# A factorization machine on one core: the high weights and their remainder made in two halves of the rows

**Trace summary.** How to read it: one execution, slowest core, us unless ns; L and a number is a source line. 1 busy time by engine, 2 the same in 40 slices (tenths; PEclk the granted TensorE clock), 3 DMA queues, 4 the chain that set the end, 5 groups by cost and what they waited for, 6 DMA issues and landing times.

```text
span 199.5 us, 3219 instructions
## 1 busy us (share of the span) xinstructions
PE 69.0 (35%) x1264; PEld 58.2 (29%) x1264; DVE 109.0 (55%) x94; ACT 1.7 (1%) x3; POOL 0.2 (0%) x4
## 2 busy tenths in 40 slices
PE   0000137304720571067006600760175027437373
PEld 0000026203610461056005500640154026325263
DVE  0699379108900990198029603950494059367795
ACT  2000000000000000000000000000000000000000
POOL 0000000000000000000000000000000000000000
DMA  6999999999999999999999999999999999999991
GB/s 224 472 420 447 460 460 420 434 499 434 420 420 420 420 420 420 420 420 420 460 486 420 420 460 486 420 420 420 420 420 420 420 463 392 433 420 420 394 408 41
DMA packets 2593, 83.31 MB, mean 418 GB/s; under 512 B 416, under 2 KB 672, under 8 KB 928
## 3 DMA queue, kind: packets, MB, share of 16 engines
q1 hardware_dynamic: 2592, 83.30, 97.0%
HBM read 83.30 MB, written 0.00 MB: 417 GB/s over the span
## 4 chain that ended last, share of the span: by engine, by line
DMA 76%; DVE 11%; PE 5%; issue 3%; DVEq 2%; SPq 1%
DMA x_ring<-x_all 76%; DVE masks L127 10%; PE acc L197 5%; SPq L107 1%; DVEq L127 1%; DVEq L147 1%; DVE sums L175 0%; DVEq L144 0%; SPq L111 0%; SPq L98 0%; DVE mask_last L167 0%; SPq L94 0%; DVE y L183 0%; DVE sums L180 0%
## 5 line engine op out<-in xcount | busy, mean ns | idle before, releaser
L127 DVE TENSOR_SCALAR masks<-x_ring 128x2048 bf16 (+1 forms) x78 | 91.5, 1217 | 81.7 <-DMA x_ring<-x_all 80.4
L197 PE MATMUL acc<-weights,masks 128*128 (+1 forms) x1240 | 67.6, 222 | 105.6 <-DVE masks L127 105.6
L197 PEld LDWEIGHTS acc<-weights,masks 128*128 128x128 bf16 x1240 | 57.2, 120 | 116.0 <-issue 115.7
L208 PE MATMUL acc<-weights,ones 1*128 1x51 bf16 x8 | 0.5, 217 | 21.9 <-DVE weights L139 21.9
L208 PEld LDWEIGHTS acc<-weights,ones 1*128 1x128 bf16 x8 | 0.4, 112 | 21.9 <-DVE weights L139 21.9
L132 DVE TENSOR_TENSOR left<-raw 128x2528 f32<-128x2528 f32 x1 | 2.8, 2795 | 5.6 <-DMA raw<-w_all 5.6
L137 DVE TENSOR_TENSOR left<-raw,weights 128x2686 f32<-128x2686 f32 x1 | 3.0, 2958 | 0.0
L139 DVE TENSOR_TENSOR weights<-left,weights 128x2686 bf16<-128x2686 f32 x1 | 3.0, 2957 | 0.0
L133 DVE TENSOR_REDUCE emb_sq<-left 128x158 f32<-128x2528 f32 x1 | 2.8, 2786 | 0.0
L191 ACT ACTIVATE sums<-sums 128x64 f32<-128x64 f32 x1 | 0.3, 256 | 194.3 <-DVE sums L175 194.3
L138 DVE CAST weights<-left 128x2686 bf16<-128x2686 f32 x1 | 1.6, 1566 | 0.0
(11 more groups left out here) (7 smaller groups left out, 1.0 us busy)
## 6 DMA issues: line engine op xcount, KB each, us to landing
x_ring<-x_all SPq DMA_DIRECT2D x1, 6272.0 KB, 24.2
x_ring<-x_all SPq DMA_DIRECT2D x1, 4096.0 KB, 14.6
x_ring<-x_all SPq DMA_DIRECT2D x1, 2048.0 KB, 19.1
raw<-w_all SPq DMA_DIRECT2D x1, 1343.0 KB, 5.8
x_ring<-x_all SPq DMA_DIRECT2D x1, 1024.0 KB, 21.1
x_ring<-x_all SPq DMA_DIRECT2D x1, 512.0 KB, 21.9
x_ring<-x_all SPq DMA_DIRECT2D x1, 256.0 KB, 22.1
x_ring<-x_all SPq DMA_DIRECT2D x1, 192.0 KB, 22.0
```

The costliest lines, as they stand in the source:

```text
L127: return nc.vector.tensor_scalar(masks[m][:, cols], x, 0.0, None, ALU.is_gt)
L197: last = nc.tensor.matmul(acc[:, j, 0:PARTS * COLS], mask[:, j * P:(j + 1) * P], w, start=False, stop=stop)
```

**Old kernel.**

| what | value |
|---|---|
| time, median of three runs | 201.21 us |
| profiled execution: its own time | 200.83 us |
| profiled execution: its span | 199.5 us |
| DVE busy | 109.0 us (55%) |
| PE busy | 69.0 us (35%) |
| DMA queue of the loads | 83.30 MB, 97.0% of 16 engines' span |
| chain that ended last: DMA | 76% |
| chain that ended last: DVE | 11% |
| DVE's idle time before the masks, released by DMA | 80.4 us of 81.7 us |

**Task.**

```python
B, F, D = (1024, 20000, 16)
mask = (x > 0).astype(emb_w.dtype)
ev = mask @ emb_w
rowsq = jnp.sum(emb_w * emb_w, axis=1)
sum_sq = mask @ rowsq
second = 0.5 * (jnp.sum(ev * ev, axis=-1) - sum_sq)
linear = g_bias + mask @ bias_w
y = linear + second[:, None]
```

**Change tried.** Two steps of the preparation, the copy that rounds the fp32 rows to the high part and the subtraction that leaves the remainder, are each done for rows 0 to 78 and then for rows 79 to 157. The order is copy, subtract, copy, subtract, each step behind a wait for the step before, so the preparation has nine steps instead of seven, and PE waits for nine.

```diff
-PREP_STEPS = 7
+PREP_STEPS = 9
...
             high, mid, low = (weights[:, :, part, :] for part in range(PARTS))
-            done(nc.vector.tensor_copy(high, raw[:, :, :]))
-            done(nc.vector.tensor_tensor(left[:, :, :], raw[:, :, :], high, ALU.subtract))
+            for r0, r1 in ((0, ROWS // 2), (ROWS // 2, ROWS)):
+                done(nc.vector.tensor_copy(high[:, r0:r1, :], raw[:, r0:r1, :]))
+                done(nc.vector.tensor_tensor(left[:, r0:r1, :], raw[:, r0:r1, :], high[:, r0:r1, :],
+                                             ALU.subtract))
             done(nc.vector.tensor_copy(mid, left[:, :, :]))
             done(nc.vector.tensor_tensor(low, left[:, :, :], mid, ALU.subtract))
```

**Effect.** Change in run time: -0.26%.

The changed kernel takes 200.53 us (median, 200.29 to 200.73) and the kernel before 201.06 us (200.82 to 201.29) in the same comparison. The ratio is 0.9974, with a 95% interval of 0.9963 to 0.9985: faster by 0.26%, about 0.53 us.

A forecast was written before the change was run, and what follows sets the result against it. The prediction took the loads to bound the kernel; 0.46 us more preparation would vanish in VectorE's idle time, so the sum for the end was 0. It forecast 201.2 us, range 200.9 to 201.6 us, with 0.91 for no change.

The forecast's parts named there:

- the sum for the end is 0: End of the kernel: added preparation only shrinks VectorE's 4.36 us idle time before the first mask, so the end moves 0.
- a way to a slower kernel: Loops or tail: added instructions shift code, VectorE starts late after the last load, perhaps 0.6 us, 201.8 us; chance of slower 0.05.
- The preparation's price: Preparation: two added instructions and waits cost 2 x (0.19 + 0.04) = 0.46 us, ending near 22.3 instead of 21.9 us.
- The prediction's fallback: Preparation: all four halves at half speed add 4.52 us; first masks about 0.6 us late, nearly 10 us of slack behind.
- The loads set the pace: Where the change acts: loads, not weight preparation, bound the kernel; the last-ending chain runs from 1.63 us through loads alone.

**Why the prediction was wrong.**

**The main cause.** The kernel became 0.53 us faster (201.06 to 200.53 us, ratio 0.9974) because the change puts two more instructions into VectorE's stream (96 instead of 94), ahead of what it does after the last mask. The fetch of one 8 KB packet of instructions then starts 0.37 us before the final 4 KB store is issued instead of 0.60 us after it, and the last of the store's 16 semaphore increments, for which the program's end waits, is no longer 0.48 us late. It is not the halves: with two one-element VectorE memsets in their place and copy and subtraction whole, the kernel took 200.31 us against 200.95 us (0.9971); with the halves kept and two other VectorE instructions taken out (which leaves out the quadratic correction of the output), it took 200.94 us against 200.95 us (0.9999); with two memsets on GpSimd, 200.99 us (1.0003).

**The step that failed.** The prediction said that the sum for the end is 0, because the preparation is off the path that sets the end. That is true of the work that was moved and missed what two added instructions do to everything behind them in the stream: the end came 0.50 us sooner after the store's issue. It had that thought, but only as a way to a slower kernel: shifted code that would start VectorE late in its last steps by perhaps 0.6 us, a price for which it named no row, for 201.8 us. The place was right, the sign was wrong, and what moved was the store's completion and not VectorE's start, which came 0.23 us later in just one run, with one extra VectorE memset. Of the 0.67 us between the forecast of 201.2 us and the 200.53 us measured, 0.14 us are not the change's: the kernel before itself took 201.06 us in this comparison.

One more view of the kernel before could have raised the question: of the 199.5 us, 2.0 us lie behind the issue of a store of 4 KB, and an instruction packet lies in just that stretch:

```profile
q14 instruction: 1, 0.01, 1.4%
...
y_out<-y SPq DMA_DIRECT2D x1, 4.0 KB, 2.0
```

These lines, in the DMA view from 197.53 us on, name no engine and no delay; only the runs showed that VectorE's instruction count moves this packet, and the end with it by half a microsecond. That is more than the 0.3 us that the stated range (200.9 to 201.6 us) left below its forecast of 201.2 us.

**When the last increment is late.** Four kernels have a late last increment: the kernel before, the one with one extra VectorE memset, the one with two GpSimd memsets, and the one with the halves and two other instructions taken out. In all four it comes 1.344 to 1.352 us after the fetch began, for fetches from 0.352 to 0.645 us after the store's issue. By this estimate a fetch that begins later than about 1.449 - 1.35 = 0.10 us after the issue delays the end, by as much as it begins later; it takes 1.449 us, the undisturbed last increment, from the changed kernel. With one extra VectorE memset the fetch had ended 0.11 us before the store's first packet, and the increment was still 0.226 us late. So an overlap of the packets is not needed for the delay. The Trainium skill, DMA: Bandwidth & Descriptors, section "Queues, rings and completion order", says that the semaphore increment is a strongly ordered write, "which lands only after every earlier write from that SDMA engine, across its queues". The traces agree with it as far as they go: one increment of 16 is late, and it keeps a distance of 1.34 to 1.35 us from the start of a fetch on another queue. That the fetch's own write is what the increment waits for is not seen in any record here.

**The preparation's price was mis-sized, and it did not matter.** The prediction put 0.46 us on the two added instructions and waits; the preparation grew by 1.76 us. The subtraction went about as expected, 2 x 1558 against 2958 ns. The copy did not: each half of 1343 elements takes 1554 ns, as long as the whole copy of 2686 elements took (1561 ns), so 1.16 ns for an element instead of 0.58. The prediction's fallback covered it: with all four halves at half speed (4.52 us more) it had the first masks about 0.6 us late and nearly 10 us of slack behind them. Only the copies ran at half speed. The idle time ahead of the first mask fell from 4.36 to 2.61 us, and the loads kept the masks waiting as before. By the kernel's text both sides of a half have 79 rows. The trace's records of the copies show other shapes: a half reads one run of 1343 elements and writes 79 rows of 17, odd and not equal; the whole copy reads one run of 2686 and writes 158 rows of 17, both even. The Trainium skill, VectorE: DVE Perf Modes, section "Mode 2×_2P — use both read ports for one tensor", says that this mode, with two results per cycle, requires an outermost dimension that is even, or odd and equal for source and destination. With the recorded shapes the traces agree with it (1554 ns for a half and 1561 ns for the whole); no run with 80 and 78 rows was made.

**What was right.** The loads set the pace from the first mask to the last loads: in the changed kernel VectorE waited 9.75 or 9.76 us for a load before each of the second to the eighth full slot (eight masks each), as in the kernel before, and the store was issued 0.18 us later in the changed kernel's profiled execution, by the 0.19 us that the weights landed later. With the halves kept and two other VectorE instructions taken out, the preparation was 1.5 us shorter than in the kernel before, the idle time ahead of the first mask grew from 4.36 to 5.92 us, and the kernel was no faster (0.9999). With the halves alone it was 1.76 us longer and the idle time took that up. So over this stretch the preparation's length cost or won nothing.

**What stays open.** With one extra VectorE memset, VectorE's last instruction started with a gap of 0.26 us where the other kernels have 0.03 us, which ate up what the store won. The profile names nothing for it but the instruction before. That it is the place where the fetch is asked for is a guess; no run isolated it. Nor does any run show why the fetch starts 0.37 us before the issue with the halves and only 0.05 us before it with two memsets.

**What to carry to other kernels.**

When a kernel is bound by loads and a change elsewhere adds or removes instructions, look at the last few microseconds before saying "no change": is there an instruction packet in the DMA view around the final store, and how long does a small store take to land? Here its place was worth 0.5 us, with two memsets as with two instructions of real work, so a difference of a few tenths of a per cent between two kernels is not yet a verdict on the work that was changed; a control with as many tiny instructions on the same engine tells the two apart.

**What the runs showed of the hardware.**

Where the fetch of one 8 KB packet of instructions began 0.35 to 0.65 us after a 4 KB store was issued, the last of the store's 16 increments came 0.23 to 0.52 us behind the 15th (four traces); where it began 0.05 or 0.37 us before the issue, the last came 0.013 us behind (two traces). The Trainium skill, Runtime: NRT & Kernel Launch, section "Instruction fetch mechanics", says that the sequencer fetches the next page through a DMA queue of its own while it executes the current one, and calls the cost of crossing a block boundary mostly hidden. The traces agree on a queue of its own (q14, while loads and store are on q1), and in the changed kernel no cost shows; in the kernel before the last increment was 0.48 us late.
